# An attention and expert block on one core: modulation moved forward in the prologue, products of zeros in its waits

### What is the reference?

```python
mod = (_silu(c) @ wmod).reshape(1, 6, 1, -1)       # c: [1, 256], wmod: [256, 6*256]
sa, ca, ga, sb, cb, gb = (mod[:, i] for i in range(6))
ga = (2 * (ga >= 0) - 1) * max(abs(ga), 0.25)      # the same for gb
h = layernorm(x) * (1 + ca) + sa                   # x: [1, 1024, 256]
x = x + ga * attention(h)
#   attention: RMS norm; Q, K, V = h @ W.T + h @ A.T @ B.T / 16 (LoRA); rotary embedding;
#   16 heads of 128, window of 64 keys, softmax; output weights with LoRA; plus its input h
h = layernorm(x) * (1 + cb) + sb
x = x + gb * experts(h)                            # 8 experts, the best 2 a row, and a shared one
```

### Which lines change?

On SyncE the loads of the second and third group of modulation weights are issued before the tables of the rotary embedding and no longer wait for the first fills. On TensorE the products of these groups stand ahead of the first projections instead of behind the fourth; the second group's result goes to another bank (so does a transpose of h). On VectorE the four operations on the gates stand ahead of the folds of the output weights and of the second pair's weights. On GpSimd the multiplication of the first output weights by the gate stands ahead of the rotations of Q5 and Q7, and their `lo` part between the two. On ScalarE their `hi` part and the split of the next LoRA weights stand ahead of the values V2 and V3, the split waits for an earlier fill, and the second root of the first norm stands behind the keeping of the first modulation rows. `keep_clock(n)` issues n products of 64x64 zeros on TensorE, into a bank that nothing reads then: 22 ahead of the first modulation product, 20 behind it and 14 behind the first LoRA products.

```diff
@@ -167,7 +167,7 @@
 
         FILL_BANK = bank[6:8]
         LG_BANK = bank[0]
-        H_BANK = bank[4], bank[2], bank[0], bank[3]
+        H_BANK = bank[4], bank[2], bank[0], bank[2]
 
 
         (ld_norm, ld_tab, ld_mod_a, ld_mod_b, ld_mod_c, ld_small, ld_lora, ld_lora_all, ld_c, ld_id,
@@ -309,13 +309,13 @@
             load_pair(0, 0)
             sp.dma_start(id_sb[:, :], ident).then_inc(ld_id, 16)
             sp.dma_start(nw_sb, norm_w).then_inc(ld_norm, 16)
+            sp.dma_start(wm_sb[:, :, 3 * D:5 * D], w_mod[:, :, 3 * D:5 * D]).then_inc(ld_mod_b, 16)
+            for at in (2 * D, 5 * D):
+                sp.dma_start(wm_sb[:, :, at:at + D], w_mod[:, :, at:at + D]).then_inc(ld_mod_c, 16)
             for dst, src in ((cos_sb[:, :], cos_t), (sin_sb[:, :], sin_t)):
                 sp.dma_start(dst, src).then_inc(ld_tab, 16)
             sp.wait_ge(filled, 3)
             load_lora(1)
-            sp.dma_start(wm_sb[:, :, 3 * D:5 * D], w_mod[:, :, 3 * D:5 * D]).then_inc(ld_mod_b, 16)
-            for at in (2 * D, 5 * D):
-                sp.dma_start(wm_sb[:, :, at:at + D], w_mod[:, :, at:at + D]).then_inc(ld_mod_c, 16)
             load_pair(1, 1)
             load_wo(0, 0)
             load_wo(1, 1)
@@ -427,11 +427,11 @@
             pool.wait_ge(mod_ready, 3)
             pool.memset(v_off[0:64, :, 0, :], 0.0).then_inc(zeroed, 1)
             pool.wait_ge(zeroed, 2)
-            rotate(ahead("Q", 5), 5, 0)
-            rotate(ahead("Q", 7), 7, 0)
             pool.wait_ge(mod_kept, 4)
             gate_wo(pool, ahead("P", 0), 1, 0)
+            rotate(ahead("Q", 5), 5, 0)
             lo_of_wo(1, 0)
+            rotate(ahead("Q", 7), 7, 0)
             pool.wait_ge(rotated, 12)
             lo_of_lora(3)
 
@@ -513,14 +513,17 @@
             act.activation(sil_c, c_sb, ACT.Silu).then_inc(silu_c, 1)
             act.wait_ge(zeroed, 1)
             act.activation(small[:, 84:85], k_t[:, 0, 0, 0:1], ACT.Sqrt)
-            for half in range(2):
+            def sd_before(half):
                 at = slice(4 * half, 4 * half + 4)
                 act.wait_ge(var_done, 1 + half)
                 act.activation(rstd[:, at], tmp8[:, at], ACT.Sqrt).then_inc(std_done, 1)
+
+            sd_before(0)
             act.wait_ge(mod_ready, 1)
             act.activation(mod_a[:, 1], bank[0][:, D:2 * D], ACT.Identity, bias=1.0) \
                 .then_inc(rows_kept, 1)
             act.activation(mod_a[:, 0], bank[0][:, 0:D], ACT.Copy).then_inc(rows_kept, 1)
+            sd_before(1)
 
             def hi_of_weights(of, slot, m):
                 act.wait_ge(of[1], of[3])
@@ -576,10 +579,11 @@
             keep_values(ahead("V", 0), 0, 0)
             for m in range(3):
                 hi_of_weights(ahead("G1", m), 1, m)
-            for n in range(1, 4):
-                keep_values(ahead("V", n), n, 0)
+            keep_values(ahead("V", 1), 1, 0)
             hi_of_wo(1, 0)
-            split_lora_hi(2, FILLS_AHEAD)
+            split_lora_hi(2, ahead("G1", 2)[4])
+            keep_values(ahead("V", 2), 2, 0)
+            keep_values(ahead("V", 3), 3, 0)
 
             def root_after(half):
 
@@ -866,15 +870,15 @@
             turn(ahead("Q", 2), 1, 2)
             turn(ahead("Q", 3), 1, 3)
             dve.wait_ge(mod_ready, 2)
-            dve.tensor_copy(mod_c[:, 0], bank[2][:, 0:KD])
-            dve.tensor_scalar(out=mod_c[:, 1], in0=bank[2][:, KD:2 * KD], scalar1=1.0, scalar2=None,
+            dve.tensor_copy(mod_c[:, 0], bank[3][:, 0:KD])
+            dve.tensor_scalar(out=mod_c[:, 1], in0=bank[3][:, KD:2 * KD], scalar1=1.0, scalar2=None,
                               op0=ALU.add).then_inc(cols_kept, 1)
+            keep_gates()
             fold_wo(ahead("P", 0), 16, 0)
             for m in range(3):
                 fold(ahead("G1", m), 16, 1, m)
             turn(ahead("Q", 4), 2, 4)
             turn(ahead("Q", 5), 2, 5)
-            keep_gates()
             turn(ahead("Q", 6), 3, 6)
             turn(ahead("Q", 7), 3, 7)
             dve.wait_ge(ld_mask, 16)
@@ -1110,9 +1114,19 @@
                 last.then_inc(filled, 1)
 
 
+            def keep_clock(n):
+
+
+                for _ in range(n):
+                    pe.matmul(bank[1][0:WIN, 0:WIN], k_t[:, 0, 0, 0:WIN], k_t[:, 0, 1, 0:WIN],
+                              start=True, stop=True)
+
+            pe.wait_ge(zeroed, 1)
+            keep_clock(22)
             pe.wait_ge(ld_mod_a, 16)
             pe.wait_ge(c_spread, 1)
             modulation(bank[0][:, :], 0, 512).then_inc(mod_ready, 1)
+            keep_clock(20)
 
             pe.wait_ge(ld_lora_all, 16)
             pe.wait_ge(ld_lora, 16)
@@ -1124,6 +1138,7 @@
                     last = pe.matmul(of[0][:, k * 256:k * 256 + 256], lora_all_raw[0:32, at:at + 128],
                                      lora_raw[0:32, m * 256:m * 256 + 256], start=True, stop=True)
                 last.then_inc(filled, 1)
+            keep_clock(14)
             pe.wait_ge(ld_id, 16)
 
             def turn_h(n):
@@ -1137,6 +1152,16 @@
 
             turn_h(0)
             turn_h(1)
+            pe.wait_ge(ld_mod_b, 16)
+            for j in range(2 * KD):
+                col = 3 * D + j * 128
+                for k in range(KD):
+                    last = pe.matmul(bank[3][:, j:j + 1], wm_sb[:, k, col:col + 128],
+                                     sil_c[:, k:k + 1], start=k == 0, stop=k == KD - 1)
+            last.then_inc(mod_ready, 1)
+            pe.wait_ge(ld_mod_c, 32)
+            modulation(bank[1][:, 0:D], 2 * D, D)
+            modulation(bank[1][:, D:2 * D], 5 * D, D).then_inc(mod_ready, 1)
             pe.wait_ge(w_lo_done, 1)
             pe.wait_ge(h_lo, 2)
             project(ahead("Q", 0), 0, 0)
@@ -1146,16 +1171,6 @@
             pe.wait_ge(w_lo_done, 2)
             project(ahead("Q", 2), 0, 2)
             project(ahead("Q", 3), 0, 3)
-            pe.wait_ge(ld_mod_b, 16)
-            for j in range(2 * KD):
-                col = 3 * D + j * 128
-                for k in range(KD):
-                    last = pe.matmul(bank[2][:, j:j + 1], wm_sb[:, k, col:col + 128],
-                                     sil_c[:, k:k + 1], start=k == 0, stop=k == KD - 1)
-            last.then_inc(mod_ready, 1)
-            pe.wait_ge(ld_mod_c, 32)
-            modulation(bank[1][:, 0:D], 2 * D, D)
-            modulation(bank[1][:, D:2 * D], 5 * D, D).then_inc(mod_ready, 1)
             pe.wait_ge(w_lo_done, 3)
             values(ahead("V", 0), 0, 0)
             pe.wait_ge(all_lo, 1)
```

### What did one profiled run look like?

The page is one execution under the profiler, slowest core; times in us unless marked ns, Lnnn a source line. Parts: engine busy times, 40 slices in busy tenths (PEclk is TensorE's granted clock), DMA queues, the critical chain, the costliest instruction groups (busy, mean ns, idle before and its releaser), DMA issues.

```text
span 485.3 us, 10329 instructions
## 1 busy us (share of the span) xinstructions
PE 445.8 (92%) x3813; PEld 389.2 (80%) x3815; DVE 284.0 (59%) x525; ACT 250.3 (52%) x692; POOL 232.7 (48%) x179
## 2 busy tenths in 40 slices
PE   3599799999999999999999999875899999999994
PEld 1388589888888888889889888765787888888883
DVE  3867646666665665675675674525465544554453
ACT  3432546466566465665465464464565545445441
POOL 0078797555554464465455444001244555655541
PEclk9579979999999999999999999897779999999999
DMA  8820330510600600700700300800022432333311
GB/s 254 283 94 7 91 112 2 144 60 1 172 28 0 191 9 0 199 1 0 200 0 0 82 1 1 235 1 27 1 76 76 115 108 87 108 110 91 103 54 44
DMA packets 17176, 38.45 MB, mean 79 GB/s; under 512 B 2368, under 2 KB 8640, under 8 KB 16640
## 3 DMA queue, kind: packets, MB, share of 16 engines
q1 hardware_dynamic: 17008, 38.13, 27.0%
q10 hardware_dynamic: 144, 0.00, 0.0%
HBM read 29.21 MB, written 1.05 MB: 62 GB/s over the span
## 4 chain that ended last, share of the span: by engine, by line
PE 79%; DVE 8%; ACT 5%; issue 4%; POOL 2%; DMA 1%; SPq 0%; DVEq 0%; ACTq 0%; POOLq 0%
PE bank L1061 51%; PE bank L1316 7%; PE bank L1234 6%; PE bank L1209 6%; PE bank L1220 3%; ACT probs L629 2%; DVE o_lo L919 2%; PE bank L1246 2%; PE bank L1079 1%; PE bank L1301 1%; DMA x_sb<-in_x 1%; DVE rot_b L781 1%; DVE rot_a L783 1%; ACT o_norm L643 1%; DVE res L791 1%
## 5 line engine op out<-in xcount | busy, mean ns | idle before, releaser
L1061 PE MATMUL bank<-hi_t,w_hi 128*128 128x512 f32 x240 | 99.9, 416 | 5.7 <-issue 5.7
L1061 PE MATMUL bank<-lo_t,w_hi 128*128 128x512 f32 x240 | 97.6, 407 | 0.0
L1061 PE MATMUL bank<-hi_t,w_lo 128*128 128x512 f32 x240 | 97.0, 404 | 0.0
L470 POOL TENSOR_TENSOR w_lo<-w_raw,w_hi 128x640 fp32r<-128x640 f32 x28 | 44.3, 1581 | 74.5 <-ACT w_hi L608 74.4
L629 ACT ACTIVATE probs<-probs,neg_max 128x128 f32<-128x128 f32 x128 | 49.6, 392 | 34.5 <-DVE neg_max L910 34.5
L1061 PEld LDWEIGHTS bank<-hi_t,w_hi 128*128 128x128 f32 x240 | 47.3, 197 | 15.6 <-issue 7.9
L1061 PEld LDWEIGHTS bank<-hi_t,w_lo 128*128 128x128 f32 x240 | 47.1, 196 | 10.9
L255 POOL TENSOR_TENSOR w_lo<-w_raw,w_hi 128x512 fp32r<-128x512 f32 x23 | 29.7, 1291 | 53.8 <-ACT w_hi L528 27.1
L1061 PEld LDWEIGHTS bank<-lo_t,w_hi 128*128 128x128 f32 x240 | 47.4, 197 | 7.1
L643 ACT ACTIVATE o_norm<-bank,row_inv 128x128 f32<-128x128 f32 x128 | 34.9, 383 | 23.1 <-PE bank L1234 23.1
L545 ACT ACTIVATE v_sb<-bank 128x512 f32<-128x512 f32 x32 | 19.0, 593 | 53.5 <-PE bank L1061 53.5
(11 more groups left out here) (147 smaller groups left out, 1194.6 us busy)
## 6 DMA issues: line engine op xcount, KB each, us to landing
w_raw<-in_w_up SPq DMA_DIRECT2D x28, 320.0 KB, 3.1
w_raw<-in_w_qkv SPq DMA_DIRECT2D x8, 768.0 KB, 5.7
v_off<-v_sb SPq DMA_DIRECT2D x8, 512.0 KB, 6.0
v_off<-v_sb SPq DMA_DIRECT2D x8, 448.0 KB, 4.0
wo_raw<-in_w_down SPq DMA_DIRECT2D x28, 128.0 KB, 2.0
lora_raw<-in_lora_pairs SPq DMA_DIRECT2D x9, 384.0 KB, 4.5
wo_raw<-in_w_o SPq DMA_DIRECT2D x8, 256.0 KB, 5.7
v_off<-in_w_mod SPq DMA_DIRECT2D x2, 512.0 KB, 4.9
```

What stands on the lines that cost most here:

```text
L470: pool.tensor_tensor(out=w_lo[:, s % 2, 0, 0:UPW], in0=raw_up(s), in1=w_hi[:, s % 2, 0, 0:UPW].bitcast(f32), op=ALU.subtract) \
L1061: last = pe.matmul(dst, lhs(a, at), rhs(b, at), start=n == 1, stop=n == 3 * len(contraction), **more)
```

### What were the times without the change?

| what | before |
|---|---|
| time, median of 3 (lowest to highest) | 486.21 us (483.43 to 486.74) |
| profiled execution: its time, its span | 487.27 us, 485.3 us |
| busy share: TensorE, VectorE, ScalarE, GpSimd | 92%, 59%, 52%, 48% |
| chain that ended last: TensorE, VectorE, ScalarE | 79%, 8%, 5% |
| mean granted clock of TensorE, 12 to 18 us and 18 to 24 us | 0.51 and 0.50 |
| mean granted clock of TensorE, 30 to 54 us | 1.00 |
| first scores start on TensorE | 48.98 us |
| first maxima of a row ready (VectorE) | 52.41 us |
| first exponentials start (ScalarE) | 57.55 us |

### What happened to the run time?

Faster: a run takes 1.2% less time than it did.

The changed kernel took 481.44 us (median of four, 476.75 to 483.10) against 486.44 us: a ratio of 0.9884, 95% interval 0.9849 to 0.9919. Ratios leave out executions that lie over 1.5% above the fastest of the same kernel, as slow ones: in that second comparison three of the changed kernel's six (484.46 to 486.56 us), and with all six its median is 483.12 us against 486.24 us before. The profiled execution took 483.10 us with a span of 481.1 us.

The account below looks back on a forecast made before the run. The prediction took TensorE, busy 92% of the span, to bound the whole program, with gains in the first 66 us staying to the end. It summed 2.5 + 6.4 - 1 to about 8 us: 478.0 us, range 474.0 to 482.5 us.

Parts of the forecast that it names:

- The sum: Whole kernel: 2.5 + 6.4 - 1 = about 8 us gained, from 486.2 to 478 us.
- the first stall: TensorE idle 2.9 us before the first projections, then at clock 0.50; 2 to 3 us gained at first scores.
- the second stall: TensorE's wait for late first exponentials, then half clock to 66 us: 3.4 us waiting and about 3 us half clock removed.
- the deduction: GpSimd gains only some 5 us, so its rotations may take back 1 us.
- The way to a slower time: Small products do not hold the clock, modulation delays everything by 4 us, gates push folds back, second wait returns: 489 us.
- the range: Whole kernel's time: between 474.0 and 482.5 us, 8 times in 10.
- The gain of over 1%: Whole kernel faster by over 1%: chance 0.84; within 1%: 0.13; slower by over 1%: 0.03.

Follow-up runs that it names:

- that second comparison: The unedited changed kernel run again against the kernel before, on one chip with the experiments: ratio 0.9860 (0.9798 to 0.9922), median of all six 483.12 us.

### Why was the prediction right in its time and wrong in its sum?

The main cause: TensorE no longer waits 2.52 and 0.88 us for the first exponentials, and no longer runs at half clock behind these waits. From first to last scores it takes 253.6 us in place of 260.1 us, 6.5 us less; the first scores themselves come 0.6 us later, so the last come 5.9 us sooner. It needs a second thing: GpSimd gets through the prologue sooner. It starts its last LoRA split ahead of the loop at 52.33 us in place of 56.70 us, early enough that TensorE does not wait for it in the first step of the loop instead. The table has all traces, in us. "Waits" are TensorE's of over 0.5 us between first and last scores. "Gates put back" is the changed kernel with the four gate operations on VectorE at their old place. "The tail's order" is the new order of gate multiply, rotations, `hi` parts and values on GpSimd and ScalarE; the "output part" is the rest of the attention output that VectorE makes in the first step.

| kernel | first scores | GpSimd's split starts | last scores | first to last scores | waits, and for what |
|---|---|---|---|---|---|
| before | 48.98 | 56.70 | 309.06 | 260.1 | 2.52, 0.88: exponentials |
| changed | 49.62 | 52.33 | 303.20 | 253.6 | none |
| changed, second trace | 48.53 | 51.49 | 302.34 | 253.8 | none |
| gates put back | 44.85 | 51.59 | 303.81 | 259.0 | 2.92: output part behind GpSimd's rotation |
| gates put back, second trace | 44.74 | 51.45 | 302.18 | 257.4 | 1.92: the same |
| order of the tail undone | 49.93 | 55.94 | 307.18 | 257.3 | 0.80, 0.88: exponentials |
| without products of zeros | 51.29 | 53.99 | 304.86 | 253.6 | none |
| tail's order alone on the kernel before | 48.90 | 55.17 | 307.41 | 258.5 | 2.49: output part behind GpSimd's rotation |
| gates put back, residual operations left out | 46.10 | 52.38 | 301.97 | 255.9 | 1.58: output part behind the next weights |

In the last row GpSimd's four operations on the residual, ahead of the loop, are left out as well.

Where TensorE has no such wait, the last scores follow the first within 253.6 to 253.8 us. Where it gets to the loop sooner (gates put back) or GpSimd later (the tail's order alone), it waits in the first step for what stands behind GpSimd's rotation, and what it had gained is lost again. The changed kernel stands where the two limits meet: the part of the attention output that waits for GpSimd's rotation is ready at 69.55 us and TensorE comes to it at 69.69 us, 0.14 us later, which is also what lies between the two in the kernels that do wait there; in its second trace TensorE waited 0.06 us. The split alone was not moved in any run; that GpSimd is the second limit is read from the waits in the traces with the gates put back and with the tail's order alone.

- The sum had 2 to 3 us from the first stall, at the first scores. This step failed. The first twelve projections did fall from 5.46 to 2.83 us and the modulation did fit into the idle stretch, but the first scores came 0.6 us later. The prediction named the gates ahead of the folds and took them for a part of the gain; they took all of it: TensorE waited 2.69 us for the fold of the output weights, and ran the next 4.56 us at a granted clock of 0.50. With the gates alone put back the first scores started at 44.85 us, 4.8 us sooner (3.8 us in a second pair of traces).
- The sum had 6.4 us from the second stall. Its size was right: from first to second scores it took 18.67 us before (67.65 minus 48.98) and 12.07 us after, 6.6 us less. Its reason was only half right. The early gate multiply and split alone, on the kernel before, removed the wait for the exponentials and brought the second scores 6.3 us sooner, yet TensorE then waited 2.49 us for the output part behind GpSimd's rotation, and the last scores came only 1.7 us sooner. The early modulation is needed because the gates are then ready sooner, so that GpSimd starts to multiply by them at 43.79 us; with the tail's order alone it waited 2.50 us for them, until 47.32 us. The place of the gates on VectorE is not what helps GpSimd: with the gates put back it started that multiplication at 43.73 us. With the tail's order undone and the rest kept, 1.9 us were left; both together give 5.9 us.
- The sum took off 1 us because GpSimd gains only some 5 us. It gained 4.4 us, and in the changed kernel next to nothing was taken back: the second scores come 6.0 us sooner and the last 5.9 us. But that is so only because the first stall was not won. With the gates put back the second scores come 9.9 us sooner than before (57.74 us), and 4.7 us of that are lost by the last scores (3.2 us in the second trace), which stand no sooner than in the changed kernel (303.8 and 302.2 us against 303.2 and 302.3 us). For the first stall that the sum counted in full, the deduction was too small.
- The way to a slower time was that the small products do not hold the clock. They did not hold it throughout: it was 0.50 from 16 to 18 us. But it was back at about 18 us, where without the zeros it came back at about 26 us and the last scores came 1.7 us later.
- The time of 478.0 us was 3.4 us too low, within the range. The sum of 8 us became 5.9 us at the last scores: about 3 us less from the first stall, and 1 us that was deducted and not lost. That the two errors partly cancel is luck. The gain of over 1% came out at 1.2%, with an interval of 0.8% to 1.5%. The 4.2 us that the two profiled spans differ is less by 1.7 us, and that is the expert part, whose time differs between executions of one kernel by up to 5.7 us (177.9 and 172.2 us) as the clock in a stretch of it is 0.68 or 1.00. Why the clock of that part differs was not tried.

### What carries over to other kernels?

Before counting a wait of the bounding engine as a gain, find the next engine that has little slack in the same stretch: read when it finishes what the bounding engine needs from it, and when the bounding engine comes to need it. Here they lay 0.14 us apart, and 4.8 us more at TensorE's first scores brought nothing at the last. An operation moved forward on a shared engine is paid by whatever stands behind it; here TensorE's wait of 2.69 us cost its length and, with 4.56 us at half clock, nearly as much again. Two changes that brought 1.7 and 1.9 us alone (in one trace each) brought 5.9 us together, as each removed one of two limits that lay close to each other.

### What did the runs show of the hardware?

The granted clock fell behind the longer of TensorE's idle stretches. In the changed kernel a wait of 1.83 us (31.74 to 33.57 us) and the 1.18 us of products behind it stood at 1.00. After the 2.69 us without work that followed, the next products ran at the lower level (1.2 GHz), 0.43 us from start to start for 512 columns in place of 0.23, until about 42 us. The Trainium skill, page "TensorE: Matmul & The Clock Gate", section "HAM oscillation — how this bites in real kernels", describes a kernel in which the products after each wait for data start cold; the trace agrees for this wait, with 4.56 us at 0.50.

Behind products of 64x64 zeros, whose result nobody reads, the full clock came back sooner: in the changed kernel the clock was 0.90 from 18 to 20 us and 1.00 from 20 us on, in the kernel without them 0.50 until about 26 us.

Not every wait dropped the clock. The same 36 products of the first step took 4.55 us in the changed kernel's second trace, where TensorE waits 0.06 us ahead of them. After waits of 2.92 us (gates put back) and 2.49 us (the tail's order alone) they took 6.04 and 6.03 us, both at a granted clock of 0.72; after waits of 1.92 us (gates put back, second trace) and 1.58 us (residual operations left out) they took 4.55 and 4.54 us, the first of them at 1.00.
